# Graph-network kernel: the dense adjacency built on the chip by matrix products instead of scattered to DRAM

### What is the reference?

```python
# x: (6250, 128); src, dst: (106250,), sorted by dst
h = jnp.maximum(_layernorm(x, axis=-1), 0.0)
x = x + _L0_gnn_ref(h, edge_index, Wl1, bl1, Wr1, gamma, beta, Wl2, bl2, Wr2)
...
def _mean_aggregate(x, src, dst):
    summed = jax.ops.segment_sum(x[src], dst, num_segments=N)
    deg = jax.ops.segment_sum(jnp.ones((src.shape[0],), x.dtype), dst, num_segments=N)
    return summed / jnp.maximum(deg, 1.0)[:, None]

def _sage_conv(x, src, dst, Wl, bl, Wr):
    agg = _mean_aggregate(x, src, dst)
    out = agg @ Wl.T + bl + x @ Wr.T
    nrm = jnp.linalg.norm(out, axis=-1, keepdims=True)
    return out / jnp.maximum(nrm, L2_EPS)

# L0: SAGE 1, ReLU, BatchNorm, SAGE 2; L1: two RGCN hops; L2: GIN; L3: anchor attention over edges
```

### What does the change do?

The matrix is no longer cleared and scattered. GpSimd gathers the edges again into tiles of four destinations, up to 128 edges each: 13 indirect DMAs find the rows, 26 fetch destinations and sources. The tiles are transposed, stored to DRAM as codes and read back by group. For each four tiles VectorE makes two sets of 0/1 matrices (the source's lane, 128 wide; source block and node, 196 wide), TensorE multiplies them, one product of 128 x 196 a tile, and ScalarE copies the counts of two tiles from PSUM into the fp8 adjacency tile. Group 0 is built before the first SAGE, group g + 1 between the products of group g. Finished tiles are stored to DRAM for SAGE 2 and GIN; SAGE 1 reads them where they were built. Degrees are counted on VectorE before the first SAGE, not by products. The counting of repeated edges (two of the three passes of 47 steps) is replaced by a check, and `source_columns` and four weight loads move behind SAGE 1.

```diff
+EDGE_LOADS = 18
+NODES_IN_TILE = 4
+KEYS = SRCS * NODES_IN_TILE
+CODES = 4
+BUILDS = P // CODES
+PAIRS_IN_GROUP = P // 2
+FULL_GROUPS = DENSE - 1
...
 
-            def clear_adjacency(first, last, done):
-
-                for g in range(first, last):
-                    group = adj[g << 22:(g + 1) << 22, :].rearrange("(p c) o -> p (c o)", p=P)[:, 0:SRCS * GW]
-                    sp.dma_start(group.rearrange("p (a c) -> p a c", c=GW),
-                                 adj_zero.bitcast(U8).unsqueeze(1).broadcast_to([P, SRCS, GW])).then_inc(done, 16)
-
...
+                for arr, a in ((dst, 1), (src, 0), (edge_type, 2)):
+                    for to, of in load_edges(arr, a, first):
+                        sp.dma_start(to, of).then_inc(edges_in, 16)
+            sp.wait_ge(edges_in, 16 * EDGE_LOADS)
+            for to, a in ((dst_rows, 1), (src_list, 0)):
+                sp.dma_start(to.rearrange("(c t p) -> t c p", p=P, c=CHUNKS), ext3[a][:, :, HALO:HALO + P]).then_inc(dst_out, 16)
             sp.wait_ge(cleared, 4)
-            for to, of in load_edges(edge_type, 2, True):
...
-            sp.wait_ge(edges_in, 16 * EDGE_LOADS)
-            sp.dma_start(dst_rows.rearrange("(c t p) -> t c p", p=P, c=CHUNKS), ext3[1][:, :, HALO:HALO + P]).then_inc(dst_out, 16)
+            sp.wait_ge(codes_copied, 2)
+            sp.dma_start(code_table, turned_codes).then_inc(codes_out, 16)
+            sp.wait_ge(codes_out, 16)
+
+            def load_codes(g, s):
+                at = g * 2 * P if isinstance(g, int) else sp.snap(g * (2 * P), min_val=0, max_val=FULL_GROUPS * 2 * P)
+                sp.dma_start(codes[s], code_table[:, bass.ds(at, 2 * P)].rearrange("p (t w) -> p t w", t=2)).then_inc(codes_in[s], 16)
+
+            def store_adjacency(g, pairs):
+                sp.wait_ge(placed, PAIRS_IN_GROUP * g + pairs)
+                group = adj[g << 22:(g + 1) << 22, :].rearrange("(p c) o -> p (c o)", p=P)
+                sp.dma_start(group[:, 0:SRCS * GW], adj_tile[g % 2].bitcast(U8)).then_inc(adj_out[g % 2], 16)
+
+            def keep_adjacency():
+                for g in range(DENSE):
+                    store_adjacency(g, PAIRS_IN_GROUP if g < FULL_GROUPS else PAIRS_IN_GROUP // 4)
+                    if g + 2 < DENSE:
+                        load_codes(g + 2, g % 2)
+
+            load_codes(0, 0)
+            load_codes(1, 1)
+            sp.wait_ge(deg_ready, 1)
+            sp.dma_start(deg_table.rearrange("(c w r) -> w c r", r=NODES_IN_TILE, w=P), deg_own).then_inc(codes_out, 16)
+            sp.wait_ge(codes_out, 32)
+            sp.dma_start(inv_deg[:, :], deg_table[0:NB * P].rearrange("(b p) -> p b", p=P), allow_slow_non_contiguous=True).then_inc(deg_in, 16)
 
...
                                 gather(G3[g][:, j, 0:P], table, stage16[u][:, t:t + 1], gathered[g])
 
-            def scatter_adjacency():
-
-                done_by = lambda g, step: max(17 * g + 40, 9 * g + 76) - 2 * (4 - step)
-                dense_by = sorted(done_by(g, step) for g in range(DENSE) for step in range(5))
-                for k in range(GROUPS):
-                    if k == 50:
-                        pool.wait_ge(repeats_t, 3)
-                    if k == 64:
-                        pool.wait_ge(split_done, 5)
-                    if k in dense_by:
-                        pool.wait_ge(dense_steps, sum(by <= k for by in dense_by))
-                    for at, batch in ((0, 0), (8, 1), (16, 2), (48, 3)):
-                        if k == at:
-                            pool.wait_ge(zeroed[batch], 16 * (1, 1, 3, DENSE - 5)[batch])
-                    if k in (0, P // GT):
-                        pool.wait_ge(cells_ready, 1 if k == 0 else 2)
-                    for t in range(k * GT, (k + 1) * GT):
-                        nc.gpsimd.indirect_dma_start(out=adj, out_offset=bass.IndirectOffsetOnAxis(ap=cell_i[:, t:t + 1], axis=0),
-                                                     in_=cell_value[:, t:t + 1].bitcast(U8), in_offset=None).then_inc(scat[k % 4], 16)
-                    if k >= 2:
-                        pool.wait_ge(scat[(k - 2) % 4], 16 * GT * ((k - 2) // 4 + 1))
-                        pool.sem_inc(landed, 1)
-                for k in (GROUPS - 2, GROUPS - 1):
-                    pool.wait_ge(scat[k % 4], 16 * GT * (k // 4 + 1))
-                    pool.sem_inc(landed, 1)
+            def align_edges():
+
+                pool.wait_ge(dst_out, 32)
+                pool.wait_ge(ranks_staged, 1)
+                for c in range(DENSE):
+                    gather(found[:, c, :], dst_rows.rearrange("(r e) -> r e", e=P), rank_i[:, c:c + 1], rows_found)
+                pool.wait_ge(starts_ready, 1)
+                for rows_of, to in ((dst_rows, own_dst), (src_list, own_src)):
+                    from_any = rows_of.rearrange("(e o) -> e o", o=1)
+                    for c in range(DENSE):
+                        gather(to[:, c * P:(c + 1) * P], from_any, start_i[:, c:c + 1], aligned)
 
...
+                    act.wait_ge(to_root, g + roots + 1)
+                    nc.scalar.activation(stat2[:, at], stat[:, at], ACT.Sqrt).then_inc(rooted, 1)
+
+                def body(g, s, pair):
+                    w = blocks_of(g) * P
+                    if is_block(g, 0):
+                        act.wait_ge(split_done, 5)
+                        act.wait_ge(table_in, 48)
+                        place_pairs(1, 1, range(PAIRS_IN_GROUP))
+                    elif is_block(g, DENSE - 1):
+                        norm(g - 3)
+                    else:
+                        place_group(g + 1, 1 - s, pair + s, PAIRS_IN_GROUP // 4 if is_block(g, FULL_GROUPS - 1) else PAIRS_IN_GROUP,
+                                    None if is_block(g, 1, 2) else lambda: norm(g - 3))
+                    act.wait_ge(multiplied_d, g + 1)
+                    nc.scalar.activation(own_s[s][:, 0:w], bank[2][:, 0:w], ACT.Copy).then_inc(own_turned, 1)
+
+                in_built_pairs(act, body)
+                for g in range(DENSE - 3, DENSE):
+                    norm(g)
...
+            act.wait_ge(codes_turned, 1)
+            for t in range(2):
+                nc.scalar.activation(turned_codes[:, :, t, :], in_tiles(psum[:, t * 2048:t * 2048 + DENSE * P]), ACT.Copy).then_inc(codes_copied, 1)
+
+            def place_pairs(g, s, pairs):
+
+                for i in pairs:
+                    act.wait_ge(built, PAIRS_IN_GROUP * g + i + 1 + BUILT_CREDIT)
+                    act.sem_inc(act_turn, 1)
+                    nc.scalar.activation(
+                        placed_at[s][:, :, i * 8:i * 8 + 8].rearrange("p b (w d) -> p b w d", d=NODES_IN_TILE),
+                        bank[6 + i % 2][:, 0:2 * KEYS].rearrange("p (w b d) -> p b w d", w=2, d=NODES_IN_TILE), ACT.Copy, saturate=False).then_inc(placed, 1)
+
+            def place_group(g, s, round_before, pairs=PAIRS_IN_GROUP, norm=None):
+
+                act.wait_ge(multiplied_d, g - 1)
+                act.wait_ge(adj_out[s], 16 * round_before)
+                place_pairs(g, s, range(9))
+                if norm:
+                    norm()
+                place_pairs(g, s, range(9, pairs))
+
+            place_pairs(0, 0, range(PAIRS_IN_GROUP))
             sqrt(stat2[:, :], stat[:, :], 1)
             normalise(1)
...
             pe.wait_ge(ident_done, 3)
-            pe.wait_ge(first_rows, 2)
-            for a in range(2):
-                last = nc.tensor.transpose(bank[6][:, a * P:(a + 1) * P], raw_f[a][:, 0:P], ident[:, :])
-            last.then_inc(edges_t, 1)
-            count_same(HALO - 1, 0, 1, P, 4, 5, 0)
-            pe.wait_ge(repeats_ready, 1)
-            nc.tensor.transpose(bank[7][:, 0:P], repeat[:, 0:P], ident[:, :]).then_inc(repeats_t, 1)
+            pe.wait_ge(bounds_ready, 1)
+            for c in range(DENSE):
+                last = nc.tensor.matmul(bank[2][:, c:c + 1], rows_below[:, c * P:(c + 1) * P], ones_b[:, :], start=True, stop=True)
+            last.then_inc(ranks_summed, 1)
             pe.wait_ge(edges_f, 3)
...
-            pe.wait_ge(flagged, 1)
...
-            count_same(HALO - 1, 0, CHUNKS, P, 6, 6, 2 * (HALO - 1))
-            pe.wait_ge(repeats_ready, 3)
+            count_same(HALO - 1, 0, CHUNKS, P, 6, 6, 0)
+            pe.wait_ge(repeats_ready, 1)
             for ch in range(CHUNKS):
                 last = nc.tensor.transpose(bank[4 + ch // 4][:, ch % 4 * P:(ch % 4 + 1) * P], repeat[:, ch * P:(ch + 1) * P], ident[:, :])
             last.then_inc(repeats_t, 1)
+
+            pe.wait_ge(w_c, 2)
+            pe.wait_ge(codes_ready, 1)
+            for t, of in enumerate((own_src_f, own_key)):
+                for c in range(DENSE):
+                    last = nc.tensor.transpose(psum[:, t * 2048 + c * P:t * 2048 + (c + 1) * P], of[:, c * P:(c + 1) * P], ident[:, :])
+            last.then_inc(codes_turned, 1)
+
+            pe.wait_ge(codes_copied, 2)
+            pe.wait_ge(flagged, 1)
```

(232 more changed lines are left out.)

154 lines of the change are left out of this document (74 added, 80 removed).

### Where does the old version spend its time?

The page is one execution under the profiler, slowest core; times in us unless marked ns, Lnnn a source line. Parts: engine busy times, 40 slices in busy tenths (PEclk is TensorE's granted clock), DMA queues, the critical chain, the costliest instruction groups (busy, mean ns, idle before and its releaser), DMA issues. The chain is left out here.

```text
span 6547.0 us, 69273 instructions
## 1 busy us (share of the span) xinstructions
PE 3336.5 (51%) x19582; PEld 2190.3 (33%) x19583; DVE 2073.9 (32%) x6136; ACT 964.5 (15%) x2120; POOL 3039.0 (46%) x3180
## 2 busy tenths in 40 slices
PE   4136553567987333333333333333996455555555
PEld 1013321233444322222223333332443344444444
DVE  5150110114124222222222222223115555555555
ACT  0010000000003000000000000001001455555554
POOL 6645556530001666666656666665000444444442
PEclk7567776778998566666655555555997677777777
DMA  8211110113216222222221111112221122222112
GB/s 230 71 60 40 40 39 20 39 40 119 85 73 175 55 68 63 70 65 67 65 56 45 45 46 45 44 45 75 103 92 46 36 40 40 40 40 40 40 40 53
DMA packets 364319, 408.74 MB, mean 62 GB/s; under 512 B 82995, under 2 KB 298970, under 8 KB 354266
## 3 DMA queue, kind: packets, MB, share of 16 engines
q1 hardware_dynamic: 262746, 295.73, 14.0%
q0 software_dynamic: 101504, 112.13, 8.0%
HBM read 299.63 MB, written 107.98 MB: 62 GB/s over the span
## 5 line engine op out<-in xcount | busy, mean ns | idle before, releaser
L653 POOL DMA_INDIRECT GS<-xw_table,stage x1664 | 1572.7, 945 | 1550.6 <-issue 1177.5
L1147 PE MATMUL psum<-HA,HT 128*128 128x512 fp8e4 (+1 forms) x5733 | 1245.5, 378 | 201.0 <-DVE HT L1793 148.2
L653 POOL DMA_INDIRECT HA<-p_table,stage x676 | 641.8, 949 | 1279.1 <-ACT stage L928 551.5
L687 POOL DMA_INDIRECT adj<-cell_value,cell_i x832 | 817.7, 983 | 595.5 <-issue 244.5
L1099 PE MATMUL psum<-GS 128*128 128x96 f32 x3328 | 684.7, 381 | 639.6 <-DMA GS<-xw_table,stage 556.6
L1099 PEld LDWEIGHTS psum<-GS 128*128 128x128 f32 x3328 | 632.4, 287 | 688.5 <-issue 685.3
L1147 PEld LDWEIGHTS psum<-HA,HT 128*128 128x128 bf16 x5733 | 552.6, 100 | 867.7 <-issue 149.5
L1610 DVE TENSOR_SCALAR GS<-iota,HT,wt 128x96 f32<-128x96 f32 x1680 | 472.0, 349 | 451.0 <-issue 448.7
L1624 DVE TENSOR_TENSOR HA<-HA,psum 128x96 f32 x208 | 52.9, 254 | 1387.7 <-remote 1029.7
L1078 PE MATMUL psum<-Wcat,HT 128*128 128x512 f32 x196 | 180.2, 1073 | 484.3 <-DVE HT L2089 454.9
L1878 DVE SCALAR_TENSOR_TENSOR GS<-psum,keep,O 128x512 f32<-128x512 f32 (+1 forms) x26 | 18.7, 720 | 1221.9 <-PE psum L1167 903.3
(11 more groups left out here) (350 smaller groups left out, 3627.3 us busy)
## 6 DMA issues: line engine op xcount, KB each, us to landing
HA<-adj SPq DMA_DIRECT2D x39, 1600.0 KB
HA<-adj SPq DMA_DIRECT2D x39, 1536.0 KB
HT<-dst_rows SPq DMA_DIRECT2D x212, 256.0 KB
xw_table<-HT SPq DMA_DIRECT2D x100, 512.0 KB, 3.2
adj<-O SPq DMA_DIRECT2D x13, 3136.0 KB, 18.4
GS<-xw_table,stage POOLq DMA_INDIRECT x1664
adj<-cell_value,cell_i POOLq DMA_INDIRECT x832
HA<-p_table,stage POOLq DMA_INDIRECT x676
```

The lines of the kernel that those rows point to most:

```text
L653: nc.gpsimd.indirect_dma_start(out=to, out_offset=None, in_=table, in_offset=bass.IndirectOffsetOnAxis(ap=idx, axis=0)).then_inc(done, 16)
L687: nc.gpsimd.indirect_dma_start(out=adj, out_offset=bass.IndirectOffsetOnAxis(ap=cell_i[:, t:t + 1], axis=0), in_=cell_value[:, t:t + 1].bi ...
L1147: last = nc.tensor.matmul(bank[s][:, 0:w], Hs4[:, b, t, :], adj_tile[s][:, b * GW:b * GW + w], start=(b == 0 and t == 0), stop=(b == SRCS ...
```

### How fast was the old version?

| what | value |
|---|---|
| time, median of 3 runs | 5339.27 us (5337.97 to 5340.47) |
| span of the profiled execution | 6547.0 us |
| busy in the span: PE, DVE, ACT, POOL | 3336.5, 2073.9, 964.5, 3039.0 us |
| scatters to the adjacency, first and last start | 39.5 and 1414.4 us |
| first split of h for SAGE 1 | 454.2 us |
| last group of SAGE 1 copied from PSUM | 1476.0 us |
| first product of SAGE 2 | 1529.8 us |

### What happened to the run time?

Faster: a run takes 3.7% less time than it did.

The kernel after takes 5139.81 us (median of 4, 5138.39 to 5140.4) against 5338.62 us: ratio 0.9627, 95% interval 0.9613 to 0.964, or 199 us less. The profiled execution of the kernel before that is shown ahead was a disturbed one, 1208 us longer than the timed ones; the times of the kernel before are read from here on in a second one (span 5348.8 us).

A forecast was written before the change was run, and what follows sets the result against it. The scatter and TensorE's degree products were taken to bound the kernel until SAGE 1 ends. SAGE 1 would end 420 us earlier, 105 left after correcting for the long profile; 190 was taken, giving 5150 us, range 4960 to 5330.

The forecast's parts named there:

- What bounds the kernel before: Before SAGE 1 ends, the scatter (832, from 40 to 1415 us) and TensorE's one-column degree products bound the kernel together.
- The 384 us of issue gaps: In TensorE's degree products before SAGE 1 ends: time lost to issue gaps, while GpSimd waits 192 us for TensorE.
- The start of SAGE 1: After the change SAGE 1 begins near 350 us, against 454 us in the profile before.
- a pass stalled for 88 us: Before SAGE 1, the third pass for repeats: most of its 88 us of stall goes.
- the two passes that went: Before SAGE 1, two of three passes for repeats go: 42 us for the 1056-wide one, some 20 for the small one.
- the build of group 0: Work added before SAGE 1, about 45 us.
- The time of a group: In SAGE 1, TensorE, VectorE and ScalarE pace a group at 56 us; 12 x 56 + 36 is about 710 us.
- the forecast's slower case: SAGE 1: half-rate comparisons and lockstep hand-over give 80 us a group, end near 1350, about 5480 us; chance of slower 0.14.
- The 17 us a group: VectorE in SAGE 1: near 17 us of epilogue a group, beside 32 us of comparisons for 32 pairs.
- ScalarE's copies: In SAGE 1, 64 copies of 392 elements a group at 0.47 us, some 40 us with waits.
- The correction for the long execution: Profile's extra 1208 us spread over 3172 indirect DMAs, 0.38 us each: some 315 us of the scatter the timed run never paid.
- From 105 to 190 us: Of 420 us earlier end of SAGE 1, 105 are left; more where the scatter waits for TensorE, so 190 taken.

### Why was the prediction right, and where a step was not?

The cause: before, the end of SAGE 1 was set by GpSimd issuing 832 indirect DMAs 1.26 us apart, the last at 1134 us, with TensorE idle 414 us for adjacency that had not arrived. Building the matrix on the chip takes that queue away and makes TensorE the bound, at 56.8 us a group. With one scatter of four the old kernel took 4988 us instead of 5340, which shows the first half. With half of the new products left out the new kernel took 93 us less, and with the 512-wide comparisons left out (13.6 of some 31 us a group that VectorE spends on comparisons) it took the same, which shows the second. Of the gain, 61 us come from the earlier start of SAGE 1 and 145 us from its shorter run (207 us between the traces at the start of SAGE 2, 199 us in the times).

The direction and the time of a group were forecast rightly; that the number came within some 10 us is luck, as the last point tells.

- **What bounds the kernel before.** The prediction named the scatter and the degree products together. That step failed: with 4 degree products a group instead of 196 the kernel took 5337.0 us, ratio 0.9995. The 384 us of issue gaps in them stood in one execution only; in the next 196 of them ran in 5 us without a gap. The scatter alone set the end.
- **The start of SAGE 1.** Forecast near 350 us, measured 272, so this term was mis-sized by 78 us; and the start that it was compared with, 454 us, was 333 us in an undisturbed execution. The move was 61 us, where the forecast had about 104. The forecast credited much of it to a pass stalled for 88 us, which was not stalled in the undisturbed execution. There VectorE waited 62 us in one piece for the store of the destinations, which was queued behind the clearing; the new kernel issues that store right after the edges are loaded. VectorE's timelines add the move up: the pass for repeats that stays starts at 99 us instead of 214, 115 us earlier, of which 62 are that wait and most of the rest the two passes that went (57 us, forecast at 62). From that pass to the first product it is then 173 us instead of 119, 54 us more, above all for codes and degrees and for the build of group 0 (41 us, forecast at 45). This is a sum of stretches: no run moved the store alone. The traffic of the clearing was not the cause: with its 13 stores put back in the new kernel, two of them ahead of that store and the rest behind it, the time rose by 11 us.
- **The time of a group.** Forecast 56 us, measured 56.8. The forecast had three engines pacing it; TensorE alone does, with 34 us of old products and 32 builds of 0.69 us. SAGE 1 was forecast at 710 us, and its last products end at 983, 711 us after 272; here two errors cancel, as the first group took 69 us and the last, of 128 destinations, 16 where 36 were put. The comparisons, forecast at 0.43 and 0.57 us, took 0.424 and 0.559: 272 elements more cost 135 ns, or 0.50 ns each. So the forecast's slower case, comparisons at half rate and 80 us a group, did not come. Its 5480 us does not follow from its own terms either: an end of SAGE 1 at 1350 instead of 1060 adds 290 us, which on 5150 is 5440. The Trainium skill, in "VectorE: DVE Perf Modes", section "The perf-mode tier table", has `tensor_tensor` on bf16 in SBUF at twice its fp32 rate; this trace agrees by the cost of an element (fp32 operations took 0.69 us for 512 elements and 1.49 for 1280, or 1.04 ns each). The 17 us a group that the forecast put beside the comparisons stand in none of the rows that it cites; VectorE's 423 busy us in SAGE 1 less 354 of comparisons leave 69, about 5 a group. ScalarE's copies, forecast at 0.47 us, took 0.495.
- **The correction for the long execution.** The forecast spread 1208 us evenly over 3172 indirect DMAs, which put 315 us into the scatter. The size was near, since the last scatter moved from 1414 to 1134 us, 280 us. The mechanism was wrong: the 1664 gathers of the two hops took 2452 us in the long execution and 2103 in the next (0.21 us each), the 676 gathers of the last layer 1383 and 853 (0.78 each). What disturbed that execution stays open.
- **From 105 to 190 us.** The forecast's own sum left 105 us of gain. It took 190, on the ground that the scatter may wait for TensorE rather than for itself, and no row gave the 85 us between. That step failed: in the undisturbed execution GpSimd waited for TensorE nowhere. Two other errors made up for it: SAGE 1 starts 78 us earlier after the change than forecast, and the last scatter before it came at 1134 us, 35 us later than the 1099 that the correction gives.

### What carries over to other kernels?

Ahead of moving work off a queue, ask what the chain behind it costs by itself: with one scatter of four the old chain ran at 40.8 us a group, so three scatters of four were worth 352 us, and a replacement that adds 16 us a group to TensorE keeps only 199 of them, though SAGE 1 starts 52 us earlier than there. When work goes from an engine that is the bound to three that were idle, add it up by engine and take the largest sum: here, with four operand slots and two banks of PSUM between the engines, TensorE stayed busy 680 of 718 us. The other engines are not far behind: with half of the new products left out, SAGE 2 began 86 us earlier and not the 132 that the products alone would give, as TensorE's waits for ScalarE's copies grew from 34 to 92 us. And where the profiled execution is far longer than the timed ones, profile again before reading any idle time in it; a gap that is not there the second time bounds nothing.

### What did the runs show of the hardware that was not expected?

- A product of 196 columns with its weight load took 0.69/4 = 0.172 us at a granted clock of 1.00 (the 2.4 GHz level), though a 512-column one with its load takes 15.70 us for 72, or 0.218 us, and a one-column one with its load 5.06/196 = 0.026 us. By columns alone, scaled from the 512-column ones, 196 would take 0.083 us, an estimate. Both operands of the new product are read with a step of four elements, and its weight load shows 115 ns instead of 95 to 100. Whether the step is the cause was not tried. The Trainium skill, in "TensorE: Matmul & The Clock Gate", section "Back-to-back issue gap", has a sustained stream of load and product at about 131 ns for 512 columns; the trace, with 218, differs, and the trace decides. It lies near the 216 ns that the same section has for an isolated product.
- An indirect DMA of GpSimd keeps its engine 0.96 us and comes every 1.26 us, whether it writes 128 bytes or, in the hops, reads 128 rows of 512 bytes (2103/1664 = 1.26 us). The wait for landing, 2.1 us in the median for the scatters and 2.5 for the gathers, is overlapped, so between these two sizes the count of such DMAs is the price and not their bytes. The Trainium skill, in "DMA: Bandwidth & Descriptors", section "Anatomy of one DMA — SWDGE (gpsimd) path", puts a fixed cost of about 2.0 us on one such DMA; the trace agrees for the landing of the scatters, and the pace is shorter than that.
